# Identity products of the matmul engine at four more waits of a two-layer transformer tower

### What does this kernel compute?

```python
h = tok(x, mask, itok, ...)                          # counts, projection to 64 channels
h = h + landmark_attention(layernorm(h), ...)        # layer 0, top 40 landmarks
h = h + ffn0(layernorm(h), ...)                      # layer 0: attention, then the first mixture
h = h + attention1(layernorm(h), Wq, Wk)             # layer 1
h = h + mixture1(layernorm(h), ...)                  # layer 1: the second mixture

def ffn0(x):      # causal attention, 4 heads of 16, with rope; then 8 experts, top 2, hidden 170
    x = x + attention(rmsnorm(x, ln1_w)) @ wo.T
    flat = rmsnorm(x, ln2_w)
    weights = top2(softmax(flat @ router_w.T))
    return x + sum(weights[:, e] * ((silu(flat @ w1[e].T) * (flat @ w3[e].T)) @ w2[e].T) for e in range(8))

def mixture1(f):  # 6 experts of three layers, 64 wide, with biases, top 2
    weights = softmax(top2(softmax(relu(f @ router_w1 + router_b1) @ router_w2 + router_b2)))
    return sum(weights[e] * expert(e, f) for e in top2)
```

### What was edited?

Four keys are added to the table: 9 identity products ahead of the transposes of the last group into the first mixture, and 4, 4 and 10 ahead of those of groups 0, 2 and 3 into the second mixture. Nothing else differs.

```diff
-FILL = {("xt", 0): 22, ("qkv", 0): 3, ("xt", 1): 8, ("s", 0): 5, ("q2T", 0): 4, ("t", 0): 3}
+FILL = {("xt", 0): 22, ("qkv", 0): 3, ("xt", 1): 8, ("s", 0): 5, ("q2T", 0): 4, ("t", 0): 3,
+        ("xt2", 3): 9, ("xt3", 0): 4, ("xt3", 2): 4, ("xt3", 3): 10}
```

### What does the profiler show before the change?

The page is one execution under the profiler, slowest core; times in us unless marked ns, Lnnn a source line. Parts: engine busy times, 40 slices in busy tenths (PEclk is TensorE's granted clock), DMA queues, the critical chain, the costliest instruction groups (busy, mean ns, idle before and its releaser), DMA issues.

```text
span 303.5 us, 4792 instructions
## 1 busy us (share of the span) xinstructions
PE 250.9 (83%) x1779; PEld 185.4 (61%) x1783; DVE 170.2 (56%) x420; ACT 109.9 (36%) x241; POOL 78.1 (26%) x121
## 2 busy tenths in 40 slices
PE   2659999788788759999889998899979559979891
PEld 1553553446566547899778797778858325636551
DVE  5648866553573465454785365633743653554964
ACT  3245413324535524424524723246325132432300
POOL 7091005751233022003103130402311230231133
PEclk9999989999999985999999999999979559986996
DMA  6602000000000000000000000000000000000001
GB/s 190 264 0 75 2 2 0 2 2 0 2 2 2 1 2 0 0 2 0 0 2 0 1 3 0 2 0 2 0 0 0 0 1 2 0 2 17 0 17 35
DMA packets 3990, 4.81 MB, mean 16 GB/s; under 512 B 2813, under 2 KB 3073, under 8 KB 3841
## 3 DMA queue, kind: packets, MB, share of 16 engines
q1 hardware_dynamic: 3668, 4.32, 4.3%
q10 hardware_dynamic: 301, 0.21, 0.3%
HBM read 4.00 MB, written 0.52 MB: 15 GB/s over the span
## 4 chain that ended last, share of the span: by engine, by line
PE 47%; DVE 29%; ACT 8%; issue 7%; POOL 5%; DMA 2%; POOLq 0%; SPq 0%; DVEq 0%; ACTq 0%
PE bank L1249 41%; DVE smax L1148 3%; DVE arena L1186 3%; ACT later L801 2%; POOL ninv L593 2%; DMA arena<-x_row 2%; PE bank L1375 2%; DVE later L1092 2%; ACT arena L774 1%; ACT L801 1%; DVE ncen L1006 1%; DVE xhl L1023 1%; DVE ynorm L1017 1%; POOL inv L562 1%; DVE x L1201 1%
## 5 line engine op out<-in xcount | busy, mean ns | idle before, releaser
L1249 PEld LDWEIGHTS bank<-w_sb,arena 128*128 128x128 f32 x416 | 54.6, 196 | 3.9
L1186 DVE TENSOR_TENSOR arena<-bank,later 128x512 f32<-128x512 f32 x44 | 30.0, 690 | 46.7 <-ACT later L801 41.0
L1249 PE MATMUL bank<-w_sb,arena 128*128 128x64 f32 (+1 forms) x416 | 53.2, 275 | 0.0
L1249 PE MATMUL bank<-xT,w_h 128*128 128x512 f32 x88 | 40.5, 460 | 2.6 <-DVE arena L1186 1.4
L801 ACT ACTIVATE later<-bank 128x512 f32<-128x512 f32 x44 | 25.8, 595 | 30.7 <-PE bank L1249 30.3
L1249 PE MATMUL bank<-xT,w_l 128*128 128x512 f32 x88 | 36.1, 410 | 0.0
L1249 PE MATMUL bank<-ident_b 128*128 128x512 bf16 x83 | 23.7, 425 | 0.4 <-DVE feats L992 0.4
L585 POOL TENSOR_SCALAR nve<-nss 128x4 f32<-128x4 f32 x16 | 3.5, 219 | 77.5 <-DVE nss L1012 77.2
L1249 PEld LDWEIGHTS bank<-xT,w_h 128*128 128x128 f32 x88 | 17.6, 200 | 8.8 <-issue 4.5
L628 POOL TENSOR_TENSOR shared<-shared,later 128x512 f32<-128x512 f32 x8 | 10.2, 1275 | 47.9 <-DVE later L1092 47.9
L1375 PE MATMUL bank<-ident,xhl 128*128 128x128 f32 x48 | 8.5, 306 | 14.3 <-DVE xhl L1023 14.2
(11 more groups left out here) (291 smaller groups left out, 466.9 us busy)
## 6 DMA issues: line engine op xcount, KB each, us to landing
later<-w SPq DMA_DIRECT2D x1, 1408.0 KB, 8.5
arena<-x_row SPq DMA_DIRECT2D x4, 256.0 KB, 5.1
mix_w<-mixw SPq DMA_DIRECT2D x1, 598.5 KB, 9.5
w_sb<-w SPq DMA_DIRECT2D x1, 512.0 KB, 3.1
out<-h SPq DMA_DIRECT2D x4, 128.0 KB, 2.0
wo_pair<-ffnw SPq DMA_DIRECT2D x8, 4.0 KB, 1.6
ffn_w<-ffnw SPq DMA_DIRECT2D x1, 117.0 KB, 5.6
att_w<-attw ACTq DMA_DIRECT2D x1, 112.8 KB, 5.0
```

The source lines that it names most:

```text
L1186: tt(hid[n], at(("u3", g))[:], gate[g % 3], ALU.mult).then_inc(s.hid_ok, 1)
L1249: return pe.matmul(o, l, r, start=start, stop=True, skip_group_check=True)
```

### What were the times without the change?

| what | value |
|---|---|
| time before, median of 3 runs (lowest to highest) | 305.17 us (303.48 to 307.44) |
| the profiled execution's own time | 305.29 us |
| its span in the profile | 303.5 us |
| PE busy | 250.9 us (83%) |
| DVE busy | 170.2 us (56%) |
| ACT busy | 109.9 us (36%) |
| POOL busy | 78.1 us (26%) |
| chain that ended last: PE, DVE, ACT, issue | 47%, 29%, 8%, 7% |
| PE's waits for DVE's low part ahead of the transposes of `stack_T` | 14.2 us in 10 waits, longest 3.2 us |

### Did it help?

Slower: a run takes 0.7% more time than it did.

The changed kernel took 308.25 us (median of 19 runs, 304.73 to 314.41), beside 305.78 us (303.38 to 311.21, 19 runs) for the kernel before: a ratio of 1.007, 95% interval 1.004 to 1.010, so about 2 us slower. Runs over 1.5% above the fastest of the same kernel are left out of every ratio here, so a ratio can differ from the quotient of two medians, which are of all runs. The profiled execution took 306.42 us with a span of 304.6 us (before: 305.29 and 303.5 us).

The account below looks back on a forecast made before the run. The prediction took PE as the busiest engine, with its clock deciding what its work costs. Its terms, +1.3 - 0.5 + 0.4 - 2.7 = -1.5 us, gave 303.6 us, between 300.8 and 306.2 us.

Parts of the forecast that it names:

- The 9 products: Last group's transposes into the first mixture: 2.1 us of products against 0.6 us idle, clock staying 1.00, +1.3 us.
- Group 0's 4 products: Wait ahead of group 0's transposes into the second mixture: 0.9 us fits into 1.41 us at full clock, 0.
- Group 2's 4 products: Second mixture, group 2: 1.7 us inside a 3.23 us wait; a third of 1.7 us half-clock loss behind saved, -0.5 us.
- Group 3's 10 products: Second mixture, group 3: +0.4 us delay, then full clock in the 9.1 us behind, -2.7 us at four chances in five.
- The strongest way to the other side: Clock falls behind group 3 anyway or elsewhere; 9 and 10 products are pure delay, 1.3 + 0.4 us, giving 306.9 us.

### Why was the prediction wrong?

The prediction said 303.6 us, a small gain, and its range ended at 306.2 us; the kernel took 308.25 us. The main cause of the loss is the 9 identity products ahead of the last group's transposes into the first mixture: they shift all later PE work by about 1.2 us, and some 70 us later TensorE's clock falls to 1.2 GHz for nearly all of 13.8 us (granted clock 0.51) in the chunks of the first mixture, where it had stayed at 2.4 GHz. From group 0's transposes into the second mixture to group 1's the same work takes 41.6 us instead of 36.3. With these 9 left out and the other products kept, the kernel took 302.2 us, a ratio of 0.9912 to the kernel before; with these 9 alone it was 1.0198, and the mean granted clock of its six executions was 0.884 to 0.915, beside 0.909 to 0.935 for the kernel before. That the fall comes with the 9 products is shown; why it comes at just that place is supported by the runs and not proved.

- **The 9 products, forecast +1.3 us.** The step that failed. It said that they cost their own length beyond an idle of 0.6 us "at a clock that was 1.00 already and stayed there". The direct part was right: the transposes came 1.2 us later. But it took the clock of all later stretches as given. In the traces that fall adds 5.3 us, four times the delay. That it hangs on where the work comes to stand and not on how much the products do, two runs support: with 4 products, which hardly delay, the fall was gone and the ratio 1.0034, not told from 1; with 19, which delay 2.2 us more than 9, it was gone too, and the ratio was 1.012. Neither is clean: the traced execution with 19 had 24 us of half clock ahead of its products where the one with 9 had 10, and five of twelve executions with 4 took 307.09 us or more at mean clocks of 0.904 to 0.919.
- **Group 0's 4 products, forecast 0.** Right: they fit into the wait, 0.45 us of idle is left, and the distance to the transposes ahead is 58.56 us for 58.67.
- **Group 2's 4 products, forecast -0.5 us.** Too much. In the kernel before the clock had been at 1.2 GHz since 233.9 us, 13.7 us ahead of these transposes, so there was no fall to keep away, and the products didn't end it. They ran inside the wait at the half clock (1.93 us for the four, where the prediction had 1.7), and the clock behind it was 0.58, 0.62 before; the distance to the next transposes is 22.83 us for 22.77. The products of groups 0 and 2 alone gave a ratio of 0.9977 (0.9945 to 1.0009).
- **Group 3's 10 products, forecast +0.4 - 2.7 us.** The gain was right, the delay of 0.4 us was not. They cost 0.06 us of delay in the trace, the 9.1 us behind them ran at 1.00 instead of 0.62, and from the transposes to the end it was 29.9 us for 33.1. Alone they gave a ratio of 0.9904, about 2.9 us. The mean clock went with it: 0.940 to 0.946 in five of eight executions, and never above 0.935 in 42 executions of the kernel before. The reason is less firm than the forecast had it: in two of five traces that have no product there, the clock stayed at 1.00 behind the same idle of 1.98 us. These two had 24 us of half clock between 100 and 127 us, all of it ahead of what was changed, and the three in which it fell had 10 us; the traced execution of the changed kernel had 10 us too, and with the 10 products it did not fall.
- **The strongest way to the other side** named a fall of the clock elsewhere, but put no price on the half clock, only 1.7 us of delay, and so came to 306.9 us. The one new stretch of half clock that did appear costs 5.3 us.

On the clock, the Trainium skill ("TensorE: Matmul & The Clock Gate", section "What's actually happening") says that the gate goes by how busy PE has been in windows that run freely and don't start anew with the kernel. No trace here shows the windows themselves, but the equal idles of 1.40 us, which brought a fall in two traces and none in six, and the fall that 9 products bring while 4 and 19 don't, agree with it.

What stays open: the place of the work against the clock's changes was moved only by products, so a shift of 1.2 us without any product wasn't tried; and each kernel has one trace, so how often each place brings the fall is seen only in the times and the mean clocks. What makes the half clock between 100 and 127 us last 10 us in one execution and 24 us in another, with the same code up to there, wasn't looked into.

### What carries over to other kernels?

Products that fill a wait pay where a stretch at the half clock begins right behind that wait and hangs on the path, and they must delay what follows by little: here ten of them took 2.33 us at a wait of 1.98 us and delayed the next transposes by 0.06 us. Where the clock is at 2.4 GHz on both sides of the wait they have nothing to give back, and if they are longer than the wait, they move all that follows; price such a shift by the longest stretch of later PE-bound work that could lose the clock, not by its own length. Time each wait's products by themselves: here a gain of 0.9% and a loss of 1.6% stood in one line of a table.

### What did the runs show of the hardware?

- In the changed kernel the clock fell about 1 us after an idle of 1.40 us, with PE busy for the other 11.12 us of the 12.52 us up to the fall. It fell in the same way with the 9 products alone, and did not fall at the same work and the same idle in six other traces.
- Once down, it stayed down for nearly all of a stretch of 13.8 us (granted clock 0.51) although PE was busy 13.74 us of them, with the chunks' matmuls of 512 columns, their second products of 64, and products of 256 and 128 columns between them.
- Code that was the same in all eight traces, up to the transposes of group 2 into the first mixture, took 111.2 to 117.9 us, with 10.2 to 23.9 us at the half clock between 100 and 127 us.
- More identity products needn't cost more: 19 at one wait gave a ratio of 1.012 (1.0072 to 1.0168) to the kernel before, 9 gave 1.0198 (1.0136 to 1.026), and five of the six executions with 19 took less than every one of the six with 9.
